# A decoder layer with a causal convolution: the last of a chain of sums moves from GpSimd to VectorE

**Profiler page.** The page is one execution under the profiler, slowest core; times in us unless marked ns, Lnnn a source line. Parts: engine busy times, 40 slices in busy tenths (PEclk is TensorE's granted clock), DMA queues, the critical chain, the costliest instruction groups (busy, mean ns, idle before and its releaser), DMA issues.

```text
span 2033.9 us, 44848 instructions
## 1 busy us (share of the span) xinstructions
PE 1957.5 (96%) x15500; PEld 1608.4 (79%) x15500; DVE 1541.8 (76%) x4948; ACT 928.3 (46%) x3481; POOL 824.9 (41%) x947
## 2 busy tenths in 40 slices
PE   6899999999999988999999999999998999999899
PEld 6788888888888877778888888888886777777687
DVE  6777777777777766667777777777677799999887
ACT  4545545555545544445555554555554222222333
POOL 4444433333333332323333332323332566666554
PEclk9999999999999999999999999999999999999899
DMA  6156111111111221112111111111104543333343
GB/s 211 43 130 142 54 63 53 53 66 62 53 53 64 84 70 56 48 57 73 65 53 53 53 53 53 53 53 63 53 32 155 166 114 91 92 93 95 98 145 120
DMA packets 71538, 162.20 MB, mean 80 GB/s; under 512 B 6656, under 2 KB 15232, under 8 KB 71184
## 3 DMA queue, kind: packets, MB, share of 16 engines
q1 hardware_dynamic: 62720, 142.48, 21.2%
q0 software_dynamic: 3840, 8.39, 2.3%
q10 hardware_dynamic: 4752, 8.46, 1.1%
HBM read 108.96 MB, written 50.41 MB: 78 GB/s over the span
## 4 chain that ended last, share of the span: by engine, by line
PE 84%; DVE 8%; issue 4%; ACT 3%; POOL 1%; DVEq 0%; DMA 0%; ACTq 0%; POOLq 0%
PE banks L528 21%; PE banks L1138 16%; PE banks L590 15%; PE banks L543 9%; PE banks L567 8%; PE banks L553 5%; PE banks L521 4%; PE banks L1342 4%; DVE pr L878 2%; DVE m L854 2%; ACT pr L664 1%; ACT m L651 1%; DVE banks L872 1%; PE banks L478 1%; PE banks L1332 1%
## 5 line engine op out<-in xcount | busy, mean ns | idle before, releaser
L664 ACT ACTIVATE pr<-pr,mx 128x128 f32<-128x128 f32 x1024 | 399.0, 391 | 420.6 <-DVE mx L878 420.6
L739 POOL TENSOR_TENSOR m<-m,rope_sb 128x512 f32<-128x512 f32 x160 | 206.9, 1293 | 521.4 <-ACT m L651 521.4
L528 PE MATMUL banks<-xTh,wh 128*128 128x256 f32 x1280 | 378.4, 296 | 2.2 <-DVE xTl L838 1.4
L528 PE MATMUL banks<-xTl,wh 128*128 128x256 f32 x1280 | 364.6, 285 | 0.0
L528 PE MATMUL banks<-xTh,wl 128*128 128x256 f32 x1280 | 364.2, 285 | 0.0
L1138 PE MATMUL banks<-kv,tap 128*128 128x288 f32 x1280 | 320.5, 410 | 2.6 <-issue 1.2
L1138 PEld LDWEIGHTS banks<-kv,tap 128*128 128x128 f32 x1280 | 238.1, 190 | 84.6 <-issue 22.8
L528 PEld LDWEIGHTS banks<-xTh,wh 128*128 128x128 f32 x1280 | 248.2, 194 | 4.6 <-issue 2.2
L528 PEld LDWEIGHTS banks<-xTl,wh 128*128 128x128 f32 x1280 | 248.5, 194 | 0.0
L528 PEld LDWEIGHTS banks<-xTh,wl 128*128 128x128 f32 x1280 | 247.7, 194 | 0.0
L887 DVE TENSOR_TENSOR den<-ac,es 128x4 f32<-128x4 f32 x256 | 53.0, 207 | 251.5 <-ACT es L667 251.3
(11 more groups left out here) (110 smaller groups left out, 3824.4 us busy)
## 6 DMA issues: line engine op xcount, KB each, us to landing
tap<-padded_taps SPq DMA_DIRECT2D x64, 256.0 KB, 3.3
kk<-in_ctxt SPq DMA_DIRECT2D x64, 192.0 KB, 3.5
x_in<-in_x SPq DMA_DIRECT2D x16, 512.0 KB, 3.9
xt_split<-xTh SPq DMA_DIRECT2D x16, 512.0 KB, 2.7
xt_split<-xTl SPq DMA_DIRECT2D x16, 512.0 KB, 4.0
xb<-in_x SPq DMA_DIRECT2D x16, 512.0 KB, 4.7
factors<-in_factors POOLq DMA_DIRECT2D x8, 1024.0 KB, 9.0
x_part_rows<-x SPq DMA_DIRECT2D x16, 512.0 KB, 3.1
```

Source lines behind the costliest of these rows:

```text
L528: last = pe.matmul(bank[:, h * T:(h + 1) * T], w[:, n, c, h * P:(h + 1) * P], a[:, s, c, :], start=(c == 0 and i == 0), stop=(c == KD - 1 ...
L664: act.activation(pr[:, s, a, cols], pr[:, s, a, cols], ACT.Exp, bias=mx[:, s, i:i + 1], scale=-1.0, accum_out=ac[:, s, i:i + 1])
L739: pool.tensor_tensor(m2[:, s], m2[:, s], rope_sb[:, 1 if i == 0 else 0, 1:3], ALU.mult).then_inc(sin_ready, 1)
```

**Timings so far.**

- time, median of 3 runs: 2035.22 us (2033.96 to 2035.71)
- the profiled execution: 2035.71 us, span 2033.9 us, granted TensorE clock 0.992
- PE (TensorE matmuls) busy: 1957.5 us, 96%
- DVE (VectorE) busy: 1541.8 us, 76%
- ACT (ScalarE) busy: 928.3 us, 46%
- POOL (GpSimd) busy: 824.9 us, 41%
- convolution stage, by its results `res`: 1592.4 to 1908.5 us of the span

**Reference program.**

```python
# k = v = ctx, q = layernorm(x), 16 batches, 32 heads of 8 channels, L = 512 positions
kv = jnp.einsum('bhil,bhjl->bijhl', k_, v_)                 # 8 x 8 products, symmetric: 36 kept
y = jnp.fft.irfft(rfft(kv, n=2*L) * rfft(ssm_kernel, n=2*L), n=2*L)[..., :L]
out = y + kv * D[None, None, None, :, None]
out = jnp.einsum('bijhl,bhil->bjhl', out, q_)               # the sum over i, 8 terms
```

**Modification.** The sum on GpSimd (`last_sum`) becomes one on VectorE, behind the sum that fed it, with the output `res` as before. The intermediate sum is written to PSUM (the fourth block of `y`) in place of `terms`. The semaphore `one_added` stays within VectorE; TensorE waits for `res_ready` where it waited for `one_added`. VectorE's wait for `res_ready` at the start of a unit goes, and the new sum waits for `one_added` of its own unit and for `res_placed` of the unit before the last. GpSimd only forms the products.

```diff
@@ -1092,17 +1093,9 @@
             projected(pool)
         pairs(pool, u)
 
-    def last_sum(pool, u):
-        n, s = CD * BG, u % 2
-        pool.wait_ge(one_added, u + 1)
-        wait(pool, res_placed, u - 1)
-        pool.tensor_tensor(res[:, s], terms[:, s, :, n:2 * n], terms[:, s, :, 2 * n:3 * n], ALU.add).then_inc(res_ready, 1)
-
     def gpsimd(pool):
-        for u in range(NCU):
-            if u + 2 < NCU:
-                pairs(pool, u + 2)
-            last_sum(pool, u)
+        for u in range(2, NCU):
+            pairs(pool, u)
 
     def fetch(act, u):
         bg, h, s = where(u)
@@ -1132,7 +1125,7 @@
         s = u % 2
         pe.wait_ge(tap_landed[s], 16 * (u // 2 + 1))
         pe.wait_ge(kv_ready, u + 1)
-        wait(pe, one_added, u - 1)
+        wait(pe, res_ready, u - 1)
         for d in range(KD):
             for c in range(d, KD):
                 last = pe.matmul(y[:, s, c, 0:NY], tap[:, s, d * P:(d + 1) * P], kv[:, s, c - d, :],
@@ -1157,7 +1150,6 @@
         for u in range(NCU):
             s = u % 2
             dve.wait_ge(qs_ready, u + 1)
-            wait(dve, res_ready, u - 1)
             dve.wait_ge(conv_done, u + 1)
             yy = y[:, s, :, 0:NY]
             q0 = qs[:, s, :, 0:8, :].rearrange("p c i b -> p c (i b)")
@@ -1188,14 +1180,17 @@
             dve.tensor_tensor(tt[:, :, 0:2 * n], tt[:, :, 3 * n:5 * n], y[:, s, :, 0:2 * n],
                               ALU.add).then_inc(two_added, 1)
             dve.wait_ge(two_added, u + 1)
-            dve.tensor_tensor(tt[:, :, 2 * n:3 * n], tt[:, :, 0:n], y[:, s, :, 2 * n:3 * n],
+            dve.tensor_tensor(y[:, s, :, 3 * n:4 * n], tt[:, :, 0:n], y[:, s, :, 2 * n:3 * n],
                               ALU.add).then_inc(one_added, 1)
+            dve.wait_ge(one_added, u + 1)
+            wait(dve, res_placed, u - 1)
+            dve.tensor_tensor(res[:, s], tt[:, :, n:2 * n], y[:, s, :, 3 * n:4 * n], ALU.add).then_inc(res_ready, 1)
@@ -1319,7 +1314,7 @@
             t, b = v % 2, v // 2
             if has(v, 0):
                 if v < 2:
-                    pe.wait_ge(one_added, NBG * CH - 1)
+                    pe.wait_ge(res_ready, NBG * CH - 1)
                 pe.wait_ge(res_placed, CH * (b // BG + 1))
                 wait(pe, x2_ready, v - 1)
                 for c in range(KD):
@@ -1335,7 +1330,7 @@
                 pe.wait_ge(n_lo, v - 2)
                 if v == 3:
                     pe.wait_ge(f_lo, KD)
-                    pe.wait_ge(one_added, NBG * CH)
+                    pe.wait_ge(res_ready, NBG * CH)
                 wait(pe, fin_ready, v - 4)
                 for c in range(KD):
                     for n, (a, f) in enumerate([(nTh, fh), (nTl, fh), (nTh, fl)]):
```

More of the change, by code:

```diff
@@ L1004, in conv_part @@
 def conv_part(nc, ctx, space, ctx_in, pad_dram, q2_dram, x1t_stored, qk_done, v_done, m_ready, sin_ready, v_ready, qr_ready,
-              masked, pt_masked, ot_lo, out_done, x1_ready, x1t_evac, tap_out, one_added, res_ready, res_placed):
+              masked, pt_masked, ot_lo, out_done, x1_ready, x1t_evac, tap_out, res_ready, res_placed):
     def sem(name):
@@ L1027, in conv_part @@
     two_added = sem("two_added")
+    one_added = sem("one_added")
     NCU = NBG * CH
@@ L1190, in vector, with mix_part @@
             dve.wait_ge(two_added, u + 1)
-            dve.tensor_tensor(tt[:, :, 2 * n:3 * n], tt[:, :, 0:n], y[:, s, :, 2 * n:3 * n],
+            dve.tensor_tensor(y[:, s, :, 3 * n:4 * n], tt[:, :, 0:n], y[:, s, :, 2 * n:3 * n],
                               ALU.add).then_inc(one_added, 1)
+            dve.wait_ge(one_added, u + 1)
+            wait(dve, res_placed, u - 1)
+            dve.tensor_tensor(res[:, s], tt[:, :, n:2 * n], y[:, s, :, 3 * n:4 * n], ALU.add).then_inc(res_ready, 1)
     Conv = namedtuple("Conv", "first_loads first_pairs first_queries first_products sync tensor scalar gpsimd vector")
     return Conv(first_loads, first_pairs, first_queries, first_products, sync, tensor, scalar, gpsimd, vector)
-def mix_part(nc, ctx, space, x1_dram, bias, out, x1_stored, out_done, qk_done, qr_ready, f_in, one_added, res_placed):
+def mix_part(nc, ctx, space, x1_dram, bias, out, x1_stored, out_done, qk_done, qr_ready, f_in, res_ready, res_placed):
     NV = B * NT
@@ L1400, in decoder_layer @@
         tap_out = sem("tap_out")
-        one_added = sem("one_added")
         res_ready = sem("res_ready")
@@ L1404, in decoder_layer @@
         conv = conv_part(nc, ctx, space, ctxt, pad_dram, q2_dram, x1t_stored, qk_done, v_done, m_ready, sin_ready, v_ready,
-                         qr_ready, masked, pt_masked, ot_lo, out_done, x1_ready, x1t_evac, tap_out, one_added, res_ready, res_placed)
-        mix = mix_part(nc, ctx, space, x1_dram, bias, out, x1_stored, out_done, qk_done, qr_ready, f_in, one_added, res_placed)
+                         qr_ready, masked, pt_masked, ot_lo, out_done, x1_ready, x1t_evac, tap_out, res_ready, res_placed)
+        mix = mix_part(nc, ctx, space, x1_dram, bias, out, x1_stored, out_done, qk_done, qr_ready, f_in, res_ready, res_placed)
         attention = attention_part(nc, ctx, space, conv, mix, x, wqkv, bqk, bv, wout, bout, sinks, rope, masks, ident, factors,
```

**Predicted.** It took a TensorE-VectorE loop over two PSUM halves to bound the convolution stage: 31 loops' growth 14.1 us, last unit's delay 0.5 and waits 0.6 make +15.2 us, so 2050.4 us, between 2045 and 2054; slower 0.94.

**Effect.** The edit cost 0.86% of the run time.

The changed kernel took 2051.36 us (median of 4, 2049.78 to 2053.88) against 2034.59 us for the kernel before (median of 4, the three runs above and one more, 2031.66 to 2035.71): ratio 1.0086, 95% interval 1.0068 to 1.0103. It is slower by 16.8 us. The execution profiled took 2049.21 us with a span of 2047.4 us, 13.5 us above the span of before.

A forecast was written before the change was run, and what follows sets the result against it.

The forecast's parts named there:

- What bounds the stage is a loop of both engines over two halves of PSUM: Convolution stage: TensorE waits for VectorE's sum to free its PSUM half; loop of two units 10.03 us, 5.015 a unit.
- The loop was checked by the spacing of the 64 sums of `res`: Convolution stage: the sums stand 316.1 us apart over 63 steps, 5.017 us a unit, agreeing with the loop's 5.015.
- The new sum costs 0.42 us and 0.03 to start: VectorE, ahead of TensorE's release: the loop grows by about 0.455 us; 31 loops 14.1 us, last unit's delay 0.5.
- further 0.02 us in each loop for an additional wait instruction: Convolution loop: an estimated additional wait instruction of 0.02 us in each loop, 0.6 us in all.
- VectorE alone needs 5.12 us a unit: Convolution stage: 4.66 + 0.455 us, less than the 5.24 of half the new loop, so VectorE doesn't set the pace.
- The way to no slowdown: VectorE's last sum doesn't release TensorE; idle 0.27 and 0.44 us absorbs the new sum; about 2036 us, same 0.04.
- The work taken off GpSimd brings nothing: Convolution stage: 0.73 us a unit less on GpSimd releases nothing that was late.
- The sum, 15.2 us: Whole kernel: the forecast's total slowdown, +15.2 us, giving 2050.4 us.

**Why the prediction was right.**

The main cause: the added sum stands between the matmuls of a unit and the release of the half of PSUM that they filled (the semaphore by which VectorE lets TensorE fill it again), and TensorE, released by `res_ready`, starts the unit after next that much later. The loop of two units went from 10.03 to 10.47 us, 31 loops of 0.44 us (the 64 units are 32 pairs, with 31 steps between them) are 13.6 us, and the last unit's own delay of 0.46 us makes 14.1, against 13.9 us in the traces. Given the same eight operations on VectorE but TensorE released by the sum before, with the intermediate sum in SBUF, the kernel took 2037.53 us against 2035.78 us for the kernel before, a difference within the noise. With nothing but the semaphore of that kernel changed back, so that TensorE waits for the last sum again, it took 2050.56 us against 2035.48 us. And the kernel before, with VectorE's work untouched but TensorE waiting for GpSimd's last sum, took 2060.49 us against 2035.78 us. So the cost is the later release, and not VectorE's additional work.

Point by point:

- *What bounds the stage is a loop of both engines over two halves of PSUM, although the matmuls look solid.* Right. The 0.12 us between the last sum of VectorE and the next weight load wasn't chance: the load moved with the sum that releases it. Without one of its ten products a unit the kernel before took 2020.39 us against 2035.78 us, 15.4 us less, half of the 30 us that TensorE was spared. By the Trainium skill, Perfetto Trace Analysis, section "Identifying the Most-Contended Engine", the busy share of the matmuls is no good measure of headroom, and that of the weight loads is to be used instead, together with the share of peak arithmetic. The trace of before agrees: of 50 us the matmuls were busy 49.93 us and the loads 36.99, and the 20 loads of a unit spanned 4.66 us of its 5.02. In its section "Optimization Strategy" the same page reads a gap that repeats as a sign that there may not be enough SBUF or PSUM for the next tile; here the gap of 0.27 and 0.44 us between the loads of two units held such a wait, for a half of PSUM; what a third part of PSUM would bring, no run shows.
- *The loop was checked by the spacing of the 64 sums of `res`, 5.017 us a unit.* The figure agreed in part by luck. The first of these sums was late by 3.9 us, since GpSimd was forming pairs, and that made up for an uneven start of the stage (VectorE's first two units stood 7.59 us apart); without that delay the same check gives 5.08. The steady pace is read from the chain: 10.03 us a loop.
- *The new sum costs 0.42 us and 0.03 to start.* Right: 0.42 us, starting 0.46 us after the sum it depends on. With the sum ahead of it at 0.43 us in place of 0.42, VectorE's chain grew from 4.66 to 5.13 us. The loop grew by 0.44 us and not by 0.47, since the other part, from the first load of a unit to VectorE's products, came out shorter (5.22 us instead of 5.25). Why, no run shows. The prediction's further 0.02 us in each loop for an additional wait instruction, 0.6 us in all, was an estimate, and nothing in the traces answers to it.
- *VectorE alone needs 5.12 us a unit.* Too much: with nothing to wait for it took 5.04 us from unit to unit, as the first products of a unit start before the record of the last sum ends (0.34 us after its start, and it lasts 0.42). The conclusion stood, as the new loop takes 5.24 us a unit.
- *The way to no slowdown: TensorE isn't released by VectorE's last sum, and VectorE's idle time swallows the new one.* The first condition doesn't hold in the change as made. Where the edit with the early release makes it hold, the idle time does swallow the sum, and the kernel is no slower beyond the noise.
- *The work taken off GpSimd brings nothing.* Right: its busy time fell from 33.30 to 24.82 us of 50, and nothing started sooner for it that TensorE or VectorE waited for: VectorE reached its third unit 13.88 us after its first in the kernel before and 13.84 us in the changed one.
- *The sum, 15.2 us.* The median moved by 16.8 us, and the interval of the ratio holds 13.8 to 21.0 us; the spans of the two traces differ by 13.5 us, and the measured loop gives 14.1. The rest is within the spread of about 4 us between executions of one kernel, and no trace puts a cause to it.

**What to carry to other kernels.**

With two buffers between two engines the pace is half of the loop through both (producer, handoff, consumer and release), as long as each engine alone needs less than that for a unit; add up the loop before asking which engine is busier. In such a loop what stands ahead of the release costs in full, once every two units; what stands behind it is free up to the consumer's idle time. So an operation may be moved to the consumer if it reads nothing of the buffer: keep its inputs elsewhere and release first. Here the release behind the last sum cost 15.1 us (2050.56 against 2035.48), and the release ahead of it 1.8 us, within the noise (2037.53 against 2035.78).

**What the runs showed of the hardware.**

- In these traces an operation of VectorE that depends on nothing just written starts before the record of the one ahead ends: 0.34 us after the start of a sum of 0.42 us, and 1.14 us after one of 1.23 us. One that waits for the result of the one ahead starts 0.03 to 0.04 us after its end. Between the two spacings lies 0.1 us for each operation of a chain.
- From the end of the VectorE sum that releases TensorE to its next weight load it took 0.11 to 0.12 us in each trace with such a release. Where GpSimd's sum gave the release, that sum started 0.08 us after VectorE's ended, and the load 0.12 us after its own end.
- The Trainium skill, SBUF — State Buffer, section "SBUF: two separate sides", says that a VectorE operation with two SBUF inputs and a GpSimd one that reads SBUF lock each other out of a shared pair of ports. No run here shows a wait of that kind. With both inputs in SBUF and the early release the last sum took 425 ns, in the changed kernel, with one input in PSUM, 420 ns; GpSimd's products took 2.25 us in both, though with both inputs in SBUF they began 0.11 us before that sum ended. The overlap is short and the profile's spans on GpSimd are rough, so this does not test the rule.
